# A perceiver kernel on eight cores: the first stage's start is interleaved anew, its pair sums share a bank, and the linear attention's bias rows load with its weights

## The chip, the cores and the metric

The kernel runs on one Trainium2 chip, on all 8 of its cores. The time is that of the slowest core, in microseconds on the device. Two cores compute each of the four batch elements; every core runs the same program.

## The reference

`x` is [4, 128, 128] and the context [4, 2048, 128]. Six residual layers follow each other. The change touches the first two:

```python
x = x + _L0_xattn_ref(ctx_1024, _layernorm(x), mask, ...)   # stage "xa"
x = x + _L0_attn_ref(_layernorm(x), ...)                    # stage "la"
x = x + _L0_ffn_ref(...)      # six layers of local attention and gated feed-forward
x = x + _L1_xattn_ref(...)    # two-way cross-attention with the context
x = x + _L1_attn_ref(...)     # causal linear attention
x = x + _L1_ffn_ref(...)      # mixture of experts
```

Stage xa: context and latents are layer-normed, each with its gain and bias (`ln_x_g`, `ln_x_b`, `ln_l_g`, `ln_l_b`). Queries come from the 128 latents (Wq, 16 heads of 64); keys and values from the 2048 context tokens and the 128 latents (Wkv). Queries and keys are RMS-normed per head, then a masked softmax over 2176 keys, values, and Wout. Stage la: linear attention with elu(.)+1 features, biases bq, bk, bv, and a feed-forward of 512.

## The kernel before

A program of its own for each engine, written by hand, with semaphores between them. In each engine the order is the order of the text. SP issues the loads.

**Stage xa, start.** The context lies in 16 token tiles of 128, loaded in four groups of four. VectorE measures each group (`measure`: mean and variance), GpSimd takes the power -1/2 (`power`, L439), VectorE standardises the four tiles into `z` (`prepare`, L819), TensorE turns them (`turn_context`, L585), ScalarE applies gain and bias on the way out of PSUM (`keep_context`, L767). All four groups go this way before the first projection. Between the turns TensorE runs matmuls whose result nobody reads (`stay_warm`, L633; 24 ahead of the latents' turn, then 1, 2, 2, 0). GpSimd takes all six roots first, then forms a bound on the normed tokens from the gain and bias rows (`bounds`, `below`, `bound`: L455 to L463), then fills (`shift`, `mask_rows`) and copies (`shift_T`) tables: L464 to L469.

**Stage xa, projection loop.** `batch(b)` runs over t: t = 0 is the query tile, 1 to 17 the key tiles. For each, TensorE projects 128 tokens onto 1024 columns (`project`, L521) into one of three pairs of banks; ScalarE squares (L704); VectorE sums per head (L828); GpSimd clamps the sum (L482); ScalarE takes the root (L708); VectorE inverts it (L832); GpSimd refines it in four small operations (L476 to L479); VectorE multiplies (`normalise`, L840); TensorE turns the result (`turn`, L533, three behind: LAG); ScalarE keeps it (L716, L719). `project(t)` for t >= 3 waits for `normalise(t-3)`, for t = 1 and 2 for the square of t-1.

**Stage xa, attention.** 8 pairs of heads p, each in 5 units c of up to four key tiles. `score(p, c)` (L572, L576), `exponent` (L736), `keep_prob` (L743, the high half of the probabilities in half precision), the low halves by VectorE (`keep_low`, L878, even head) and GpSimd (L499, odd head), and `gather` two units behind (BEHIND; L602): 24 matmuls that sum the tokens by probability, the even head in bank 6, the odd one in bank 7. Meanwhile `rough_score(p+1, .)` (L552) and `mask_part` (L864) find the next pair's maxima, `row_max`, `turn_shift` and `keep_shift` (L727) hand them to the next pair's first score. At c = 1 `normalise_gathered(p-1)` divides: VectorE the reciprocals of both sums (L883) and the odd head (L887), ScalarE the even one (`keep_gathered`, L747); the next pair's first `gather` waits for both. At c = 3 `turn_gathered` (L612) and `keep_out_turned` (L751, behind `keep_prob` of that unit), at c = 4 `value` (L619).

**Stage la.** The bias rows `row_k`, `row_v` (each spread to 128 partitions, 512 KB) are loaded at the head of SP's queue of this stage (L1034, L1035), ahead of the loads for the next stage; all other weights of this stage were loaded during stage xa. TensorE: keys (L1080), queries in two halves (L1067), `project_value(0)`, then query half 1, `sum_up(0)`, `project_value(1)` (L1062), `sum_up(1)`, `sum_up(2)` (L1075), four matmuls of `stay_warm` (L1054), then the products with the query features (L1100). VectorE: `keep_value`, `query_feature` (L1186), `keep_sums` (L1190), then the division (L1210 to L1212) of each of three groups.

## Time and profile before

| | us |
|---|---|
| median of 3 runs | 503.61 |
| the runs | 502.41, 503.61, 518.93 |
| the profiled execution's own time | 502.95 |
| its span (slowest core, core 3) | 501.1 |
| spans of cores 0 to 7 | 500.7, 496.1, 497.3, 501.1, 496.0, 495.5, 499.4, 496.8 |
| its stages on core 3: xa, la, all later ones | 0 to 220.6, 221.7 to 254.0, 254.9 to 501.1 |
| one pair of heads in stage xa (score to score, core 3) | 106.7 to 122.4 |
| busy: PE, DVE, ACT, POOL | 436.6, 307.7, 280.2, 178.1 |

The metric is the profiled execution's time, 1.85 us more than the span of its slowest core. Busy shares run over stages with different limits.

### The profile page before, as it was taken

To read this page: it belongs to the slowest core of one execution; us is meant where nothing else is said; L and a number is where in the kernel's file an instruction comes from. 1 tells how busy PE (TensorE), PEld (TensorE's weight loads), DVE (VectorE), ACT (ScalarE), POOL (GpSimd) and SP (SyncE) were. 2 spreads that over 40 slices of the span, in tenths; PEclk is the share of its full clock that TensorE was granted. 3 is DMA by queue.
4 is the path that set the end of the run, shared out by engine and by line. 5 is a ranking of instruction groups with operands and counts; after the bars stand their busy time and mean duration, and the time that the engine had idled before them with its cause. 6 is when DMAs were issued, how large, how long until landed. Compare 5 with 4: busy or idle time off the path is not lost. (4 is left out here: it accounts for less than half of the span.)

```text
span 501.1 us, 9417 instructions; the slowest of 8 cores (495.5 to 501.1 us)
## 1 busy us (share of the span) xinstructions
PE 436.6 (87%) x3570; PEld 327.0 (65%) x3570; DVE 307.7 (61%) x798; ACT 280.2 (56%) x487; POOL 178.1 (36%) x264
## 2 busy tenths in 40 slices
PE   6779997899999999978868988989989899896984
PEld 5535554677776777764744957849669487594764
DVE  2979887666776567233547558385593764932465
ACT  1346776667767677726326466475563755633512
POOL 1667674633433334320055043070440703500000
PEclk9899998799999999987999999999999999996999
DMA  4700570000000000018800046570340600000000
GB/s 121 178 2 1 155 88 0 2 3 1 2 3 3 1 1 1 3 51 233 273 1 0 1 136 150 139 225 2 95 133 0 216 12 0 3 1 1 1 0 6
DMA packets 25929, 28.13 MB, mean 56 GB/s; under 512 B 3834, under 2 KB 22556, under 8 KB 25116
## 3 DMA queue, kind: packets, MB, share of 16 engines
q1 hardware_dynamic: 25868, 27.53, 20.3%
q8 instruction: 28, 0.46, 0.4%
q14 instruction: 17, 0.14, 0.1%
q10 hardware_dynamic: 16, 0.00, 0.0%
HBM read 27.44 MB, written 0.07 MB: 55 GB/s over the span
## 5 line engine op out<-in xcount | busy, mean ns | idle before, releaser
L499 POOL TENSOR_TENSOR xa_p_T<-xa_prob,xa_p_T 128x512 f16<-128x512 f32 (+1 forms) x40 | 50.5, 1270 | 71.4 <-ACT xa_p_T L743 71.4
L736 ACT ACTIVATE xa_prob<-xa_bank,xa_gain 128x1024 f32<-128x1024 f32 (+1 forms) x40 | 42.9, 1073 | 31.8 <-PE xa_bank L576 24.3
L864 DVE CUSTOM_DVE_ANT_0 xa_w_q<-xa_bank,xa_pen 128x512 bf16<-128x512 f32 (+1 forms) x80 | 45.3, 606 | 22.7 <-PE xa_bank L552 22.7
L602 PE MATMUL xa_bank<-xa_x_halves,xa_p_T 128*128 128x129 f16 (+1 forms) x816 | 53.6, 221 | 3.2 <-ACT xa_o L747 3.2
L602 PEld LDWEIGHTS xa_bank<-xa_x_halves,xa_p_T 128*128 128x128 f16 x816 | 48.0, 98 | 11.4 <-issue 9.9
L878 DVE TENSOR_TENSOR xa_p_T<-xa_prob,xa_p_T 128x512 f16<-128x512 f32 (+1 forms) x40 | 32.1, 804 | 26.6 <-ACT xa_p_T L743 26.6
L576 PE MATMUL xa_bank<-xa_queries,xa_keys 64*128 64x128 f32 x544 | 43.0, 296 | 0.0
L576 PEld LDWEIGHTS xa_bank<-xa_queries,xa_keys 64*128 64x128 f32 x544 | 35.1, 195 | 8.0 <-issue 7.5
L521 PE MATMUL xa_bank<-xa_w_kv,xa_xn_T 128*128 128x512 f32 x68 | 33.7, 618 | 5.8 <-DVE xa_p_T L840 3.5
L743 ACT CAST xa_p_T<-xa_prob 128x1024 f16<-128x1024 f32 (+1 forms) x40 | 36.7, 917 | 1.3
L124 POOL TENSOR_TENSOR lt_ln_rstd<-lt_ln_var,g_mhalf 128x1 f32<-128x1 f32 x7 | 3.8, 548 | 86.6 <-DVE lt_ln_var L114 86.6
L704 ACT ACTIVATE xa_prob<-xa_bank 128x1024 f32<-128x1024 f32 x18 | 18.5, 1026 | 20.9 <-PE xa_bank L521 20.9
L1347 POOL TENSOR_TENSOR lt_t<-lt_raw,lt_rot 128x512 f32<-128x512 f32 x12 | 15.2, 1271 | 31.8 <-ACT lt_raw L1559 31.8
L1440 PE MATMUL lt_bank<-lt_v,lt_p_T 128*128 128x65 f32 x192 | 24.3, 275 | 1.4 <-ACT lt_p_T L1579 1.4
L533 PEld LDWEIGHTS xa_bank<-g_ident,xa_p_T 128*128 128x128 f32 x144 | 17.7, 148 | 11.9 <-issue 10.8
L1440 PEld LDWEIGHTS lt_bank<-lt_v,lt_p_T 128*128 128x128 f32 x192 | 22.9, 191 | 2.9 <-ACT lt_p_T L1579 2.8
L521 PEld LDWEIGHTS xa_bank<-xa_w_kv,xa_xn_T 128*128 128x128 f32 x68 | 11.5, 189 | 19.8 <-issue 8.1
L1378 PE MATMUL lt_bank<-g_lt_w_qkv,lt_xs_T 128*128 128x512 f32 x48 | 22.1, 600 | 1.6 <-ACT lt_sq L1555 1.0
L840 DVE TENSOR_TENSOR xa_p_T<-xa_bank,xa_rn 128x1024 f32<-128x1024 f32 x18 | 22.0, 1223 | 2.2 <-POOL xa_rn L479 0.4
L1543 ACT ACT_TABLE_LOAD x18 | 23.1, 1283 | 0.3
L1654 DVE TENSOR_REDUCE lt_bank<-lt_sq 128x8 f32<-128x512 f32 x24 | 15.4, 687 | 12.3 <-ACT lt_sq L1555 12.3
L533 PE MATMUL xa_bank<-g_ident,xa_p_T 128*128 128x128 f32 x144 | 20.1, 286 | 3.1 <-ACT xa_keys L719 3.1
(442 smaller groups left out, 1015.0 us busy)
## 6 DMA issues: line engine op xcount, KB each, us to landing
g_lt_w_qkv<-in_L_ffn_Wqkv_dram SPq DMA_DIRECT2D x6, 1536.0 KB
g_lt_w_o<-in_L_ffn_Wo_dram SPq DMA_DIRECT2D x6, 512.0 KB
g_lt_w<-in_L_ffn_W_dram SPq DMA_DIRECT2D x6, 341.0 KB
g_ctx_raw<-in_ctx_dram SPq DMA_DIRECT2D x4, 256.0 KB, 6.0
xa_w_kv<-in_L_xattn_Wkv_dram SPq DMA_DIRECT2D x2, 512.0 KB, 11.7
g_me_e<-in_L_ffn_ew_dram SPq DMA_DIRECT2D x2, 512.0 KB, 5.5
g_lt_gains<-in_L_ffn_gains_dram SPq DMA_DIRECT2D x6, 128.0 KB
g_lt_w<-in_L_ffn_W_dram SPq DMA_DIRECT2D x6, 128.0 KB
```

Source lines behind the costliest of these rows:

```text
L499: nc.gpsimd.tensor_tensor(p_T[:, u % RING, 1, 1, 0:n], prob[:, u % RING, 1, 0:n], p_T[:, u % RING, 0, 1, 0:n], ALU.subtract).then_inc(low_ ...
L521: mm = nc.tensor.matmul(bank[:, 2 * (t % LAG) + c, :], keys, w, start=True, stop=True)
L533: mm = nc.tensor.transpose(bank[:, 6 + half, c * P:(c + 1) * P], kn[:, t % 2, k * P:(k + 1) * P], ident[:])
L576: mm = nc.tensor.matmul(bank[:, sim_banks(u)[e], j * P:(j + 1) * P], keys[half(e), t, p, :], queries[half(e), p, :], start=False, stop=(j ...
L602: mm = nc.tensor.matmul(bank[:, 6 + e, 0:n], p_T[:, u % RING, p_half, e, j * P:(j + 1) * P], x_halves[:, t, x_half, 0:n], start=(t == 0 an ...
L736: nc.scalar.activation(prob[:, u % RING, :, 0:n], bank[:, first:first + 2, 0:n], ACT.Exp, bias=exp_bias, scale=unit).then_inc(exp_ready, 1)
L743: nc.scalar.copy(p_T[:, u % RING, 0, :, 0:n], prob[:, u % RING, :, 0:n]).then_inc(p_high, 1)
L864: nc.vector.tensor_tensor_reduce(out=unused[:, e, 0:n], in0=bank[:, rough_banks(p, c)[e], 0:n], in1=pen[:, lo:lo + n], scale=1.0, scalar=- ...
L878: nc.vector.tensor_tensor(p_T[:, u % RING, 1, 0, 0:n], prob[:, u % RING, 0, 0:n], p_T[:, u % RING, 0, 0, 0:n], ALU.subtract).then_inc(low_ ...
L1378: nc.tensor.matmul(bank[:, m, :], xs_T[:], w_qkv[:, u, first:first + WG], start=True, stop=True).then_inc(proj_ready, 1)
L1440: mm = nc.tensor.matmul(bank[:, OUT_BANK[grp][e], i * (DH + 1):(i + 1) * (DH + 1)], p_T[:, j, i, :], v[:, h, :], start=True, stop=True)
L1543: nc.scalar.activation(warm[:], ident[:, 0:1], function)
```

## The change

Stage xa, start. `project(0, 0)` and `project(0, 1)` stand between the turns of the context's groups 0, 1 and 2, and the fourth turn stands behind `project(0, 2)`; the matmuls of `stay_warm` between the turns are gone, and 16 stand ahead of the latents' turn where 24 stood. Groups 1 to 3 are standardised by ScalarE (`standardise`: scale and bias from two columns, `rstd` and the new `offset` = -mean x rstd, made by two small GpSimd operations each); VectorE keeps group 0 and the latents. ScalarE also makes the two signed parts of the bound (four Relu operations), which GpSimd no longer makes, and a second preload of the root's table follows them. GpSimd's fills and copies stand ahead of the second root, the bound between the fourth root and the fifth. VectorE forms `own_rows` ahead of the loop, `weigh_gains` behind the first head sum, and the latents' own gain and bias at t = 9. ScalarE writes the latents' turned tile at once into `xn_T`. Several buffers are laid over others (`lat_n`, `gain_rows`, `own_rows`, `over`, `mask_rows`, `maskb`, `mask_T`).

Stage xa, attention. The even and the odd head's sums of a pair lie in one bank, pairs alternate between banks 6 and 7; `gather` of pair p waits for the division of pair p-2. VectorE divides both heads in one multiplication of 128x256; ScalarE's `keep_gathered` is gone; `keep_out_turned` stands ahead of `keep_prob`.

Stage la. The rows `bk`, `bv` load with the other weights of the stage, at the end of that list, during stage xa. `project_value(1)` stands ahead of `sum_up(0)`, the four matmuls of `stay_warm` are gone, and VectorE's `query_feature(1)` stands ahead of the last two `keep_sums`.

```diff
-    WARM = (24, 1, 2, 2, 0)
+    WARM = 16
@@ GpSimd
+            root_of(1, latent)
             nc.gpsimd.memset(pen[:, CTX:KEYS], 0.0)
...
+            nc.gpsimd.memset(mask_rows, 1.0).then_inc(shift_set, 1)
+            root_of(2, slice(0, 4))
+            root_of(3, latent)
+            pool.wait_ge(signs_ready, 4)
+            own.link(nc.gpsimd.tensor_tensor(bounds[:], bounds[:], below[:], ALU.add))
+            root_of(4, slice(4, 8))
+            offset_of(4, slice(4, 8))
+            own.link(nc.gpsimd.tensor_tensor(bound[:], bounds[:, 0:2, :], bounds[:, 2:4, :], ALU.add))
...
+            for n, c in ((5, 2), (6, 3)):
+                root_of(n, slice(4 * c, 4 * c + 4))
+                offset_of(n, slice(4 * c, 4 * c + 4))
@@ TensorE, batch
                     if t < NT:
                         project(b, t)
+                    if t == EARLY:
+                        turn_context(3)
@@ TensorE, start
-            for c in range(4):
-                turn_context(c)
-                stay_warm(WARM[c + 1])
             for t in range(EARLY):
+                turn_context(t)
                 project(0, t)
+            turn_context(2)
             batch(B - 1)
@@ TensorE, gather
-                if c == 0 and p > 0:
-                    pe.wait_ge(o_even, p)
-                    pe.wait_ge(o_odd, p)
+                if c == 0 and p > 1:
+                    pe.wait_ge(o_ready, p - 1)
...
-                            mm = nc.tensor.matmul(bank[:, 6 + e, 0:n], ...
+                            mm = nc.tensor.matmul(sums_of(p)[:, e, 0:n], ...
@@ ScalarE
+            def standardise(c):
+                act.wait_ge(offset_ready, c)
+                for t in range(4 * c, 4 * c + 4):
+                    nc.scalar.activation(z[:, t, :], ctx_raw[:, t, :], ACT.Identity, bias=offset[:, t:t + 1], scale=rstd[:, t:t + 1]).then_inc(z_ready, 1)
...
-            for c in range(4):
-                keep_context(c)
+            keep_context(0)
+            standardise(1)
+            square(0, 0)
+            keep_context(1)
+            standardise(2)
+            square(0, 1)
+            square_root(0, 0)
+            keep_context(2)
+            standardise(3)
             batch(B - 1)
@@ VectorE, normalise_gathered
-                nc.vector.tensor_scalar(o[:, 1, :], bank[:, 7, 0:D], rsum[:, 1:2], None, ALU.mult).then_inc(o_odd, 1)
+                nc.vector.tensor_tensor(o[:], sums_of(p)[:, :, 0:D], rsum[:].unsqueeze(2).to_broadcast([P, 2, D]), ALU.mult).then_inc(o_ready, 1)
@@ stage la, SP
-            sp.dma_start(row_k[:], row(io["L0_attn_bk"])).then_inc(row_k_in, 16)
-            sp.dma_start(row_v[:], row(io["L0_attn_bv"])).then_inc(row_v_in, 16)
@@ stage la, TensorE
+            pe.wait_ge(qexp_ready, 1)
+            project_value(1)
             pe.wait_ge(ones_ready, 1)
             sum_up(0)
-            pe.wait_ge(qexp_ready, 1)
-            project_value(1)
             sum_up(1)
             sum_up(2)
-            stay_warm(WARM[1])
@@ stage la, VectorE
             keep_sums(0)
+            query_feature(1)
             keep_sums(1)
             keep_sums(2)
-            query_feature(1)
```

## Rows read from the trace of the kernel before

**Rows 1.** the cores view: span and mean granted TensorE clock of one core

```profile
core 3: 501.1 us, clock 0.964
```

**Rows 2.** the page's costliest groups: mean ns of one, idle before

```profile
L704 ACT ACTIVATE xa_prob<-xa_bank 128x1024 f32<-128x1024 f32 x18 | 18.5, 1026 | 20.9 <-PE xa_bank L521 20.9
L840 DVE TENSOR_TENSOR xa_p_T<-xa_bank,xa_rn 128x1024 f32<-128x1024 f32 x18 | 22.0, 1223 | 2.2 <-POOL xa_rn L479 0.4
```

**Rows 3.** timeline, TensorE, projections of the first, fourth and last token tile

```profile
22.41 3.08 PE L521 MATMUL xa_bank<-xa_w_q,xa_xn_T 128*128 128x512 f32 x4
...
32.54 1.98 PE L521 MATMUL xa_bank<-xa_w_kv,xa_xn_T 128*128 128x512 f32 x4 [0.86 <-DVE xa_p_T L840]
...
75.11 1.99 PE L521 MATMUL xa_bank<-xa_w_kv,xa_xn_T 128*128 128x512 f32 x4 [0.26 <-DVE xa_p_T L840]
```

**Rows 4.** timeline, GpSimd, from the first constant to the first head sums

```profile
19.82 1.49 POOL L455 TENSOR_SCALAR xa_keys<-xa_rows 128x512 f32<-128x512 f32 x1
...
23.27 1.30 POOL L459 TENSOR_TENSOR xa_keys<-xa_keys 128x516 f32<-128x516 f32 x1
...
26.88 0.20 POOL L464 MEMSET xa_shift<- 128x128 f32 x1
...
29.15 0.26 POOL L482 TENSOR_SCALAR xa_ss<-xa_ss 128x16 f32<-128x16 f32 x1
```

**Rows 5.** timeline of the start, several engines: start us, us, operation

```profile
7.90 7.16 PE L633 MATMUL xa_bank<-g_ident 128*128 128x128 f32 x48
...
13.71 1.04 POOL L439 TENSOR_TENSOR xa_rstd<-xa_ve,g_mhalf 128x4 f32<-128x4 f32 x1 [0.82 <-DVE xa_ve L814]
...
13.80 1.11 DVE L819 TENSOR_SCALAR xa_xn<-g_ctx_raw,xa_mv,xa_rstd 128x128 f32<-128x128 f32 x4
...
15.28 0.46 ACT L760 ACTIVATE xa_lat_T<-xa_bank,xa_cols 128x128 f32<-128x128 f32 x1 [6.45 <-PE xa_bank L644]
...
15.97 0.77 ACT L767 ACTIVATE xa_xn_T<-xa_bank,xa_cols 128x512 f32<-128x512 f32 x1
```

**Rows 6.** first stage's weight loads: issue, then us from issue to landing

```profile
L418 SPq DMA_DIRECT2D xa_w_q<-in_L_xattn_Wq_dram x1: 429/429/429, 6.4 to 6.4; - x1
...
DMA to landing us min/median/max: 8.5/8.5/8.5
...
xa_w_kv<-in_L_xattn_Wkv_dram SPq DMA_DIRECT2D x2, 512.0 KB, 11.7
```

**Rows 7.** windows view: PE, PEld, DVE, ACT, POOL busy, granted clock, DMA

```profile
22.00:26.00 4.00, 3.49 (x7) 1.42 (x6) 2.35 (x9) 1.25 (x2) 3.69 (x5) 0.65 0.07 12
```

**Rows 8.** timeline, second and third unit of a pair, and its end

```profile
113.68 0.35 DVE L887 TENSOR_SCALAR xa_o<-xa_bank,xa_rsum 128x128 f32<-128x128 f32 x1
...
114.53 1.53 PE L602 MATMUL xa_bank<-xa_x_halves,xa_p_T 128*128 128x129 f16 x24 [0.37 <-ACT xa_o L747]
...
119.89 0.47 ACT L751 ACTIVATE xa_o_T<-xa_bank,xa_bound 128x256 f32<-128x256 f32 x1
...
121.15 1.17 ACT L727 CAST xa_shift_T<-xa_bank 1x512 bf16<-1x512 f32 x2
```

**Rows 9.** timeline, the last pair's first sums on TensorE

```profile
207.80 1.53 PE L602 MATMUL xa_bank<-xa_x_halves,xa_p_T 128*128 128x129 f16 x24 [1.02 <-ACT xa_o L747]
```

**Rows 10.** timeline of the linear attention, core 3

```profile
224.54 3.75 PE L1080 MATMUL la_bank<-g_la_w_k,la_src_T 128*128 128x512 f32 x4 [0.51 <-ACT la_src_T L1134]
...
231.19 1.14 ACT L1143 ACTIVATE la_q_neg<-la_bank,la_col_nq 128x128 f32<-128x128 f32 x4 [0.84 <-PE la_bank L1067]
...
236.95 0.68 ACT L1151 ACTIVATE la_q_exp<-la_q_neg 128x512 f32<-128x512 f32 x1
...
238.19 0.73 DVE L1190 COPY la_kv<-la_bank 64x195 f32<-64x195 f32 x2 [0.77 <-PE la_bank L1075]
...
240.20 0.17 DVE L1210 TENSOR_SCALAR la_den<-la_bank 128x6 f32<-128x6 f32 x1 [0.68 <-PE la_bank L1100]
```

**Rows 11.** the same stage on core 0, first key addition

```profile
227.53 1.29 DVE L1176 TENSOR_TENSOR la_k_lin<-la_bank,la_row_k 128x512 f32<-128x512 f32 x2 [4.02 <-DMA la_row_k<-in_L_attn_bk_dram]
```

More of the change, by code:

```diff
@@ L147, in load @@
             sp.dma_start(self.rows[:, j, :], row(io["L0_attn_" + n])).then_inc(self.loaded, 16)
+        for w, n in ((self.row_k, "bk"), (self.row_v, "bv")):
+            sp.dma_start(w[:], row(io["L0_attn_" + n])).then_inc(self.loaded, 16)
 class TransformerWeights:
@@ L399, in half, with sums_of @@
             return slice(e * DH, (e + 1) * DH)
+        def sums_of(p):
+            return bank[:, 6 + p % 2, :].rearrange("p (e n) -> p e n", e=2)
         def maxima_at(p):
@@ L446, in affine_tokens, with root_of, offset_of @@
                 nc.gpsimd.tensor_tensor(xn[:, t, :], xn[:, t, :], own_rows[:, 1, :], ALU.add).then_inc(xn_ready, 1)
-            nc.gpsimd.memset(pen[:, CTX:KEYS], 0.0)
-            latent = slice(CT, CT + 1)
-            for n, tiles in enumerate((latent, slice(0, 4), latent, slice(4, 8), slice(8, 12), slice(12, 16))):
-                pool.wait_ge(var_ready, n + 1)
-                power(rstd[:, tiles], ve[:, tiles], g["mhalf"][:, 0:tiles.stop - tiles.start]).then_inc(rstd_ready, 1)
-            pool.wait_ge(affine_in, AFFINE_KEPT)
-            nc.gpsimd.tensor_scalar(bounds[:, :, 0:D], rows[:, 0:4, :], 0.0, None, ALU.max)
-            nc.gpsimd.tensor_scalar(bounds[:, :, D], cols[:, 0:4], 0.0, None, ALU.max)
-            nc.gpsimd.tensor_scalar(below[:, :, 0:D], rows[:, 0:4, :], 0.0, None, ALU.min)
-            own.link(nc.gpsimd.tensor_scalar(below[:, :, D], cols[:, 0:4], 0.0, None, ALU.min))
-            own.link(nc.gpsimd.tensor_tensor(bounds[:], bounds[:], below[:], ALU.subtract))
-            own.link(nc.gpsimd.tensor_tensor(bound[:], bounds[:, 0:2, :], bounds[:, 2:4, :], ALU.add))
-            own.link(nc.gpsimd.tensor_scalar(bound[:, 0, :], bound[:, 0, :], NORM_MAX, None, ALU.mult))
-            own.link(nc.gpsimd.tensor_tensor(bound[:, 1, :], bound[:, 0, :], bound[:, 1, :], ALU.add))
-            nc.gpsimd.tensor_scalar(bound[:, 1, :], bound[:, 1, :], 2.0 ** -10, 1e-30, ALU.mult, ALU.add).then_inc(bound_ready, 1)
+            def root_of(n, tiles):
+                pool.wait_ge(var_ready, n)
+                power(rstd[:, tiles], ve[:, tiles], g["mhalf"][:, 0:tiles.stop - tiles.start]).then_inc(rstd_ready, 1)
+            def offset_of(n, tiles):
+                pool.wait_ge(var_ready, n)
+                own.link(nc.gpsimd.tensor_scalar(down[:, tiles], mv[:, tiles, 0], -1.0, None, ALU.mult))
+                pool.wait_ge(rstd_ready, n)
+                nc.gpsimd.tensor_tensor(offset[:, tiles], down[:, tiles], rstd[:, tiles], ALU.mult).then_inc(offset_ready, 1)
+            latent = slice(CT, CT + 1)
+            root_of(1, latent)
+            nc.gpsimd.memset(pen[:, CTX:KEYS], 0.0)
             nc.gpsimd.memset(shift[:], 0.0).then_inc(shift_set, 1)
@@ L743, in keep_prob @@
                 nc.scalar.copy(p_T[:, u % RING, 0, :, 0:n], prob[:, u % RING, :, 0:n]).then_inc(p_high, 1)
-            def keep_gathered(p):
-                act.wait_ge(rsum_ready, p + 1)
-                nc.scalar.activation(o[:, 0, :], bank[:, 6, 0:D], ACT.Copy, scale=rsum[:, 0:1]).then_inc(o_even, 1)
             def keep_out_turned(p):
@@ L756, in _ @@
             nc.scalar.copy(rows[:, 0:4, :].rearrange("p a d -> p (a d)"), bank[:, 0, :]).then_inc(affine_in, 1)
-            nc.scalar.copy(gain_rows[:], bank[:, 1, 0:2 * P].rearrange("p (a d) -> p a d", a=2)[:, :, 0:DH]).then_inc(affine_in, 1)
+            nc.scalar.copy(gain_rows, bank[:, 1, 0:2 * P].rearrange("p (a d) -> p a d", a=2)[:, :, 0:DH]).then_inc(affine_in, 1)
             act.wait_ge(affine_in, AFFINE_KEPT)
+            for j, (into, sign) in enumerate(((bounds, 1.0), (below, -1.0))):
+                nc.scalar.activation(into[:, :, 0:D], rows[:, 0:4, :], ACT.Relu, scale=sign).then_inc(signs_ready, 1)
+                nc.scalar.activation(into[:, :, D], cols[:, 0:4], ACT.Relu, scale=sign).then_inc(signs_ready, 1)
+            preload(ACT.Sqrt)
             act.wait_ge(latT_turned, 1)
-            nc.scalar.activation(lat_T[:].rearrange("p b t -> p (b t)"), bank[:, 5, 0:N], ACT.Identity,
-                                 bias=cols[:, 3:4], scale=cols[:, 2:3]).then_inc(latT_ready, 1)
-            act.wait_ge(latT_ready, 1)
-            nc.scalar.copy(xn_T[:, CTX:KEYS], lat_T[:, 0, :]).then_inc(xnT_ready, 1)
+            nc.scalar.activation(xn_T[:, CTX:KEYS], bank[:, 5, 0:N], ACT.Identity,
+                                 bias=cols[:, 3:4], scale=cols[:, 2:3]).then_inc(xnT_ready, 1)
             def keep_context(c):
@@ L927, in attention @@
                         if t == 0:
-                            bound_tokens()
+                            weigh_gains()
+                        if t == AFFINE_AT:
+                            dve.wait_ge(latn_ready, 1)
+                            affine()
                         if MASK_AT <= t < MASK_AT + 4:
@@ L1124, in _ @@
             mm.then_inc(y_ready, 1)
-            stay_warm(WARM[3])
+            stay_warm(WARM[2])
         @block.scalar
```

91 lines of the change are left out of this document (45 added, 46 removed).

## The prediction

> **What bounds the kernel now.** I read first the spans: core 3 sets the time with 501.1 us at a mean granted clock of 0.964 [rows 1]. The profiled execution's own time is 502.95, so 1.85 lies around the span; it is 0.66 below the median of 503.61, and I sum against 502.95. Then the timeline of the start. The projection loop runs at TensorE's pace once it is going: the fourth projection starts at 32.54, the eighteenth at 75.11, so 42.57 / 14 = 3.04 us each, of which 1.98 is the projection itself and the rest the turn that goes with it [rows 3]. Nothing in the change makes this period shorter, so the start counts by one number alone: when the fourth projection begins. It began 0.86 us after TensorE fell idle, released by VectorE's first normalisation. Two things lay before that. ScalarE had nothing to square, since the first projection stood behind all four turns and began at 22.41 [rows 3]; its squares and the rest of its loop work (18 in all) waited 20.9 us for projections in total [rows 2]. And GpSimd, which must clamp each head sum before a root is taken, was making constants from 19.82 on and came to the first sum at 29.15 [rows 4]. In the attention I looked for waits of TensorE on the division, and in the linear attention for what VectorE's first division waits for.
>
> **The start: what moves.** The matmuls that keep TensorE busy ended at 7.90 + 7.16 = 15.06, and the latents' turn stood behind them [rows 5]. Sixteen instead of 24 end at 7.90 + 7.16 x 16/24 = 12.7. The latents' turn then waits for VectorE alone, and the first group's turn as before for the four standardised tiles, at 13.80 + 1.11 = 14.9 [rows 5]. That turn is four products of 7.16 / 48 = 0.15, so it ends at 15.6. The first projection can follow at once: its weights landed 8.5 us after an issue at 6.4, at 14.9 [rows 6]. The key weights, by the median of the two halves, land 11.7 after an issue just behind it, at 18.6 [rows 6], close to when the second projection asks for them (below, 19.0).
>
> From 15.65 on **ScalarE** carries the start, and its queue is a sum: three evictions of a turned group at 0.77 [rows 5] are 2.3; two squares at 1.03 [rows 2] are 2.1; one root and the hand-overs, my estimate, 0.4; and three groups of four standardised tiles. No row shows this operation (SBUF to SBUF, scale and bias both from columns). Four operations on 128x128 with one column took 1.14 [rows 10], that is 0.285 each, the lower end 1.14 a group; one alone with two columns took 0.46 [rows 5], the upper end 1.84. I take 0.46 for the first and 0.35 for the others, 1.5, between the two since these have two columns but follow each other. Three groups: 4.5 (3.4 to 5.5). Sum 2.3 + 2.1 + 0.4 + 4.5 = 9.3, to 24.9. The fourth turn then takes 0.6 of TensorE, and the fourth projection begins at 25.6.
>
> The Trainium skill speaks against moving this work ("ScalarE: Activation LUTs", What ACT_TABLE_LOAD costs): an ACTIVATE takes 186 ns plus 0.833 ns an element, each column operand adds about 93 ns, and neighbours overlap by 93. An estimate by that page is 0.48 + 3 x 0.39 = 1.64 us a group, 0.4 more for the three, and a gain of 8.2 in place of the 8.6 summed below.
>
> **GpSimd** must keep up. Fills and copies (part of 26.88 to 29.15 [rows 4]) move into its idle time ahead of the context. Its second pair of roots ended 0.82 before 13.71, at 12.9. Then the joined bound parts 1.30 [rows 4], the root of four columns 1.04 [rows 5], two small steps of about 0.3 each (the clamp is 0.26 [rows 4]): 15.9, and ScalarE asks at 16.4. The rest of the bound, 24.57 to 26.88 before [rows 4], is 2.3, to 18.2; two more roots with their offsets 2 x 1.64, 19.85 and 21.5. ScalarE asks at 19.7 and 23.4. So it fits, with almost nothing to spare at the second group. The first head sum is clamped by 21.8, its root follows at 22.4, the inverse, four refinements (1.2 in all) and the normalisation at 1.22 [rows 2] end at 25.4, just ahead of 25.6. What hides weigh_gains on VectorE is the wait for that root; the four new Relu and a possible table reload lie between 8.9 and 13 on an idle ScalarE (its next step came at 15.28 after 6.45 idle [rows 5]). GpSimd's new wait for the signed parts holds up the fourth group of roots behind it, but they are ready near 11.
>
> Gain 32.54 - 25.6 = 6.9. Off it: 0.5, since VectorE gets the latents' gain and bias inside the loop in one tile, and since some operation will meet the slow clock. The start gives **6.4** (bounds: 2.1 if three projections run at half clock, 3.3, and the groups take 1.84, 1.0 more; 7.5 with 1.14 a group).
>
> **The attention.** At c = 1 TensorE waited 0.37 for ScalarE's even head before it could gather [rows 8]. That wait goes, but what is late next is VectorE's mask, on which the rough score behind the gather depends. VectorE's division becomes 128x256 from PSUM: between 0.35, the 128x128 one [rows 8], and 1.22 for 128x1024 with the same spread operand [rows 2]; on the line between them 0.47. It delays the low half and the mask queued behind it by 0.12. At the pair's end ScalarE's chain decides (the two shift copies ended at 121.15 + 1.17 = 122.32, and the next score began there [rows 8]); the moved eviction of 0.47 [rows 8] stays in the chain, but fills the bubble between exponent and copy, some 0.15. Seven pairs at 0 to 0.1 gain: **0.3** (from -0.8 to 1.0). In the last pair no rough score stands between, ScalarE's half head was queued behind a copy, and TensorE waited 1.02 [rows 9]; nothing comes in its place but a later wait of 0.1: **0.9**.
>
> **The linear attention.** VectorE's first division started at 240.20, released by the products [rows 10]. They waited for the sums kept at 238.19 to 238.92 and for the second query feature behind these, and for four idle matmuls. With the new order the second values come 0.7 earlier and the query feature starts at 236.95 + 0.68 = 237.63 [rows 10], takes 0.7, two kept sums (0.73 [rows 10]) follow, to 239.1, and the first products are done by then. Division at 239.1 instead of 240.20: **1.1**. The bias rows: on core 3 the additions follow the half-clock key projection of 3.75 [rows 10], so their transfer costs nothing; on core 0 the first addition waited for the transfer, 4.02 [rows 11], and both ran 1.29 from 227.53, perhaps 0.5 late. I enter 0.2 for the slowest core, less 0.3 for the chance that without filling matmuls something there runs slower. Moving their 1 MB into stage xa costs SP two issues at the end of its list and nobody waits there.
>
> Sum: 6.4 + 0.3 + 0.9 + 1.1 - 0.1 = 8.6. 502.95 - 8.6 = 494.4; against the median, 503.61 - 8.6 = 495.0. I forecast **495**.
>
> **The rivals.**
> First, *the start gives half of it back*: the warm-up is shorter, the filling matmuls are gone, and TensorE has holes around 13 to 15 and after each turn. The granted clock was 0.65 in 22 to 26 [rows 7], between its levels of 1.2 and 2.4 GHz, and the first projection took 3.08 against 1.98 [rows 3]. Three projections on the path at 3.08 cost 3.3 more: 498.3. The Trainium skill's rule ("TensorE: Matmul & The Clock Gate", What's actually happening) is that the throttled state is the default and activity releases it; by that rule this is what taking fillers away does, and the trace agrees only in part, as the slow stretch came with all fillers in place. Against it: the projections themselves fill the time from 15.6 on.
> Second, *the linear attention speeds up too*: its key projection took 3.75 for what takes 1.98 at full clock. The stage now comes at another moment with its rows in place; if the clock holds, 1.8 there, 0.9 in the first query half, 0.5 from the rows: 491.8.
> Third, *it doesn't do what it says*: GpSimd and ScalarE, each now a single long chain, delay the first normalisation to about where it was; only the later terms stay: 501 to 503.
> Fourth, *slower*: the shared bank. If each of the 816 gathering matmuls (34 rounds of 24, 1.53 us a round [rows 8], 64 ns each) paid for alternating between two regions of one bank, 11 ns each would eat the gain (8.6 / 816) and 23 ns each would make it 2% slower; 30 ns would give 495 + 24 = 519. For it: no row shows the even and odd head in one bank. Against it: three products in a row already go to the same region at full pace.
>
> **How the numbers follow.** No change and a change of this kernel are told apart at about 2%, that is below 493.5 or above 513.7. Forecast 0.50 (its own range 493 to 497.5, a tenth of the whole below 493.5); first rival 0.20; second 0.20; third 0.06; fourth 0.04. Faster by over 2%: 0.20 + 0.10 = 0.30; slower 0.04; within 0.66. The range takes in the forecast, most of the first rival and most of the second: 491 to 499.5.
>
> **What would show it.** The fourth projection near 25.6, the first near 15.6, the third group's standardising near 23.4 to 24.9 on ScalarE with 0.35 to 0.46 each. A period of 3.0 to 3.1 in the loop. No wait on ScalarE ahead of a gather; a pair still at 15.6 us; a gather of 24 still at 1.53. In the linear attention the time from the second query half to the first division 1.1 shorter. I am wrong if the fourth projection comes after 28, if a pair is longer, or if GpSimd is what the second standardising waits for.

## The result, and the profile after

The changed kernel takes **489.9 us** (489.21, 489.84 and 489.97 are the runs that the comparison counts) against 503.18: a ratio of **0.9737**, 95% interval 0.9713 to 0.976, so 13.3 us less. On another chip it was 0.972 (0.9675 to 0.9765). The forecast was 495, its range 491 to 499.5: the direction is right, the gain is half as large again as I said, and the time lies 1.1 below the range.

The cores view after, the span and the mean granted clock of a core. Beside core 3 of before [rows 1], the slowest is now core 5:

```profile
core 3: 487.3 us, clock 0.976
core 4: 483.7 us, clock 0.986
core 5: 487.8 us, clock 0.973
```

The cores differ by 4.1 us within one execution, so I read each stage on all eight and take the mean. The table gives the time at which each mark begins, the mean of eight cores; each kernel was profiled twice (the second profile is an experiment below).

| mark, us | before, 1st / 2nd | after, 1st / 2nd | difference of the means |
|---|---|---|---|
| first projection begins | 20.89 / 21.54 | 15.44 / 15.91 | -5.5 |
| first score begins | 90.55 / 91.37 | 83.44 / 84.00 | -7.2 |
| last addition of stage xa | 218.07 / 219.34 | 208.98 / 209.52 | -9.5 |
| first division of stage la | 237.21 / 239.22 | 226.14 / 226.67 | -11.8 |
| last addition of stage la | 250.70 / 252.72 | 239.63 / 240.16 | -11.8 |
| span | 497.86 / 500.09 | 486.31 / 486.14 | -12.8 |

So the start gave 7.2, the pairs 2.2, the linear attention 2.4, and 0.9 more appears behind it, in stages whose code is unchanged.

**The start.** TensorE's timeline on core 5 of the changed kernel (start us, us, engine, line, operation, and in brackets the idle time before with what ended it):

```profile
15.17 0.66 PE L609 MATMUL xa_bank<-g_ident,xa_xn 128*128 128x128 f32 x4 [0.27 <-DVE xa_xn L852]
15.66 1.88 PE L545 MATMUL xa_bank<-xa_w_q,xa_xn_T 128*128 128x512 f32 x4
...
19.15 1.98 PE L545 MATMUL xa_bank<-xa_w_kv,xa_xn_T 128*128 128x512 f32 x4 [0.25 <-ACT xa_prob L727]
...
22.27 1.98 PE L545 MATMUL xa_bank<-xa_w_kv,xa_xn_T 128*128 128x512 f32 x4 [0.25 <-ACT xa_prob L727]
24.59 0.66 PE L609 MATMUL xa_bank<-g_ident,xa_xn 128*128 128x128 f32 x4 [0.34 <-ACT xa_xn L795]
25.11 1.98 PE L545 MATMUL xa_bank<-xa_w_kv,xa_xn_T 128*128 128x512 f32 x4
```

The first projection at 15.66 and the fourth at 25.11 answer to 22.41 and 32.54 [rows 3], and no projection takes 3.08 any more. ScalarE carries the start, as the sum had it; its third group of standardised tiles:

```profile
22.11 0.21 ACT L731 ACTIVATE xa_root<-xa_ss 128x16 f32<-128x16 f32 x1
22.22 0.78 ACT L788 ACTIVATE xa_xn_T<-xa_bank,xa_cols 128x512 f32<-128x512 f32 x1
22.88 1.66 ACT L795 ACTIVATE xa_xn<-g_ctx_raw,xa_offset,xa_rstd 128x128 f32<-128x128 f32 x4
24.43 1.02 ACT L727 ACTIVATE xa_prob<-xa_bank 128x1024 f32<-128x1024 f32 x1
```

The offset that the second group waits for was made by GpSimd at 19.06, before ScalarE asked at 19.66, and the first head sum was clamped at once where it had waited until 29.15 [rows 4]:

```profile
19.06 0.25 POOL L469 TENSOR_TENSOR xa_offset<-xa_down,xa_rstd 128x4 f32<-128x4 f32 x1
...
20.96 0.25 POOL L505 TENSOR_SCALAR xa_ss<-xa_ss 128x16 f32<-128x16 f32 x1
```

The windows view of the same core (length, then the busy time and count of PE, PEld, DVE, ACT and POOL, then the granted clock). Where before had 0.65 [rows 7], TensorE is now at 1.00, its level of 2.4 GHz:

```profile
18.00:22.00 4.00, 3.27 (x12) 1.51 (x12) 3.64 (x13) 4.00 (x8) 2.96 (x7) 1.00 0.73 199
22.00:26.00 4.00, 3.41 (x11) 1.59 (x11) 2.97 (x5) 4.00 (x10) 1.18 (x6) 1.00 0.00 0
```

And the page's two groups that answer to [rows 2]: squares wait 14.1 us for projections, not 20.9, while the normalisation is unchanged.

```profile
L727 ACT ACTIVATE xa_prob<-xa_bank 128x1024 f32<-128x1024 f32 x18 | 18.4, 1024 | 14.1 <-PE xa_bank L545 14.1
L873 DVE TENSOR_TENSOR xa_p_T<-xa_bank,xa_rn 128x1024 f32<-128x1024 f32 x18 | 22.0, 1222 | 1.9 <-POOL xa_rn L502 0.2
```

**A pair.** Core 5, TensorE and then VectorE. The gather that waited 0.37 for ScalarE [rows 8] starts at once. The next wait is 0.37 for VectorE's mask, just behind it. The division of both heads takes 0.42:

```profile
106.85 1.54 PE L625 MATMUL xa_bank<-xa_x_halves,xa_p_T 128*128 128x129 f16 x24
108.76 0.23 PE L576 MATMUL xa_bank<-xa_keys,xa_queries 64*128 64x128 bf16 x2 [0.37 <-DVE xa_mx L897]
```

```profile
106.44 0.42 DVE L920 TENSOR_TENSOR xa_o<-xa_bank,xa_rsum 128x256 f32<-128x256 f32 x1
106.79 0.69 DVE L911 TENSOR_TENSOR xa_p_T<-xa_prob,xa_p_T 128x512 f16<-128x512 f32 x1
107.40 0.68 DVE L897 CUSTOM_DVE_ANT_0 xa_w_q<-xa_bank,xa_pen 128x512 bf16<-128x512 f32 x1
```

From division to division a pair takes 15.49 where it took 15.63, on every core; the last pair 10.61 instead of 11.75.

**The linear attention.** Core 3 of the changed kernel had half clock there, as before [rows 10], core 5 did not. Key projection and, from VectorE's rows, first division on core 3:

```profile
213.58 3.75 PE L1109 MATMUL la_bank<-g_la_w_k,la_src_T 128*128 128x512 f32 x4 [0.51 <-ACT la_src_T L1162]
...
228.04 0.17 DVE L1236 TENSOR_SCALAR la_den<-la_bank 128x6 f32<-128x6 f32 x1
```

The same on core 5:

```profile
215.22 1.96 PE L1109 MATMUL la_bank<-g_la_w_k,la_src_T 128*128 128x512 f32 x4 [0.51 <-ACT la_src_T L1162]
...
226.89 0.17 DVE L1236 TENSOR_SCALAR la_den<-la_bank 128x6 f32<-128x6 f32 x1
```

From the last addition of stage xa to this division core 3 took 19.88 before and takes 18.68 now, both at half clock; core 5 takes 15.74. The slowest core of before had its half clock in both places, in the first pair (22.32 from the first score to the first division, where a core at full clock takes 20.47) and here; the slowest of after has it in the first pair, and then not in this stage but just behind it:

```profile
242.90:249.70 6.80, 5.53 (x12) 2.39 (x10) 2.44 (x5) 3.22 (x6) 4.11 (x6) 0.50 0.00 0
```

Slowest against slowest, the first score is 7.3 earlier (91.17 to 83.90), the pairs 1.9 shorter, this stretch 4.1 (19.88 to 15.74): 13.3, which is the whole difference of 501.1 to 487.8. From the division to the end both take 260.95, but by coincidence: core 5 loses 1.6 to the stretch shown (cores 0 to 4 of the same execution take 259.2 to 259.4), and gains as much further on, mostly near 450 us, where its half clock lasts 6.8 us and that of core 3 of before 10.2.

### The profile page after: what moved, and what is told of

Same layout as the page of the kernel before. It is cut to its first block and busy times, and to the rows that moved or that the text cites. A ratio compares the mean times of both kernels' runs of the same rounds, so it can differ in the third digit from the quotient of the medians.

```text
span 487.8 us, 9340 instructions; the slowest of 8 cores (483.7 to 487.8 us)
## 1 busy us (share of the span) xinstructions
PE 430.0 (88%) x3536; PEld 322.5 (66%) x3536; DVE 305.3 (63%) x786; ACT 283.1 (58%) x495; POOL 175.8 (36%) x266
## 5 line engine op out<-in xcount | busy, mean ns | idle before, releaser
L897 DVE CUSTOM_DVE_ANT_0 xa_w_q<-xa_bank,xa_pen 128x512 bf16<-128x512 f32 (+1 forms) x80 | 45.3, 606 | 20.9 <-PE xa_bank L576 20.9
L911 DVE TENSOR_TENSOR xa_p_T<-xa_prob,xa_p_T 128x512 f16<-128x512 f32 (+1 forms) x40 | 33.6, 841 | 25.2 <-ACT xa_p_T L766 25.2
L1373 POOL TENSOR_TENSOR lt_t<-lt_raw,lt_rot 128x512 f32<-128x512 f32 x12 | 15.3, 1271 | 32.7 <-ACT lt_raw L1585 32.7
L727 ACT ACTIVATE xa_prob<-xa_bank 128x1024 f32<-128x1024 f32 x18 | 18.4, 1024 | 14.1 <-PE xa_bank L545 14.1
L1404 PE MATMUL lt_bank<-g_lt_w_qkv,lt_xs_T 128*128 128x512 f32 x48 | 23.9, 640 | 1.2 <-ACT lt_sq L1581 0.7
L1466 PEld LDWEIGHTS lt_bank<-lt_v,lt_p_T 128*128 128x128 f32 x192 | 22.9, 191 | 2.9 <-ACT lt_p_T L1605 2.9
L1569 ACT ACT_TABLE_LOAD x18 | 23.1, 1283 | 0.3
L545 PEld LDWEIGHTS xa_bank<-xa_w_kv,xa_xn_T 128*128 128x128 f32 x68 | 11.5, 189 | 15.3 <-issue 8.1
```

The lines of the kernel that those rows point to most:

```text
L545: mm = nc.tensor.matmul(bank[:, 2 * (t % LAG) + c, :], keys, w, start=True, stop=True)
L897: nc.vector.tensor_tensor_reduce(out=unused[:, e, 0:n], in0=bank[:, rough_banks(p, c)[e], 0:n], in1=pen[:, lo:lo + n], scale=1.0, scalar=- ...
L911: nc.vector.tensor_tensor(p_T[:, u % RING, 1, 0, 0:n], prob[:, u % RING, 0, 0:n], p_T[:, u % RING, 0, 0, 0:n], ALU.subtract).then_inc(low_ ...
L1404: nc.tensor.matmul(bank[:, m, :], xs_T[:], w_qkv[:, u, first:first + WG], start=True, stop=True).then_inc(proj_ready, 1)
L1466: mm = nc.tensor.matmul(bank[:, OUT_BANK[grp][e], i * (DH + 1):(i + 1) * (DH + 1)], p_T[:, j, i, :], v[:, h, :], start=True, stop=True)
L1569: nc.scalar.activation(warm[:], ident[:, 0:1], function)
```

## The experiments

Times are ratios to the kernel before, on the same chip, with their intervals. Beside them stands the mean span over cores of the counted executions; the kernel before had 499.2 to 499.6 by that measure on each chip, the changed kernel 485.8 and 486.4, so differences of a few tenths say nothing. The diffs show the main lines of an edit, some in short form.

**The start alone**: pairs and linear attention as before.

```diff
-  sums_of(p)[:, e, 0:n]                    +  bank[:, 6 + e, 0:n]
-  query_feature(1); keep_sums(1 and 2)     +  keep_sums(1 and 2); query_feature(1)
-  w.row_k, w.row_v                         +  row_k, row_v loaded in stage la
```

> Both parts undone, only the changed start stays. Theory A: 503.2 - 6.7 (mean gain up to the last projection) = 496.5, minus some 0.4 up to the first score: 496. If the start were worth all of the surplus it would be 492. Theory B: the start shifts all later stages against the clock's stretches, so 494.5 with stretches of 6.8 at the end, 496.5 with 10.2.

0.9827 (0.9789 to 0.9864), mean span 490.4: 8.8 less. The first score stands at 82.9 on the mean core, 8.0 less than before, and the other 0.8 is spread over the later stages. In microseconds that is 494.5, less than theory A's 496; theory B had 494.5 too, but with stretches of 6.8 us near the end, and they are 10.2 on all cores. Neither theory holds as it stands.

**The linear attention undone**, all else as changed.

```diff
-  project_value(1); sum_up(0)              +  sum_up(0); project_value(1); stay_warm(4)
-  query_feature(1); keep_sums(1 and 2)     +  keep_sums(1 and 2); query_feature(1)
-  w.row_k, w.row_v                         +  row_k, row_v loaded in stage la
```

> The changed kernel with its linear-attention part undone: bias rows loaded in that stage, old order, four filling matmuls. The changed kernel took 489.9 us, the one before 503.2, so 4.7 more was gained than the 8.6 summed. Theory A (mis-sized terms): the linear attention is worth 2.0 and not 1.0, so this kernel takes 491.5 to 492.3, and from the stage's first to its end the cores need 1.2 to 2.7 us more. Theory B (clock and place): the terms were right and the rest comes from half-clock stretches in the unchanged stages, which were 10.2 us at about 450 in the kernel before and 6.8 in the changed one; then this kernel may land anywhere from 490.5 to 494 and its late stretches tell where.

0.9788 (0.975 to 0.9827), mean span 488.5. A core at full clock (core 7) needs 17.77 to the first division, one at half clock 19.88, so order, fillers and rows together are worth 2.0 and 1.2 there (theory A's size). But the extra 0.8 at full clock is the row's and not the order's. On core 7 `row_k` was issued at 211.2 and landed 4.6 later, at 215.9, and both key additions ran right then; without that wait they come 0.85 and 0.6 sooner behind the last addition of stage xa, as on core 5 of the changed kernel (below; 6.06 against 5.21 for the first):

```profile
215.90 1.29 DVE L1204 TENSOR_TENSOR la_k_lin<-la_bank,la_row_k 128x512 f32<-128x512 f32 x2 [2.27 <-PE la_bank L1108]
```

```profile
216.36 0.69 DVE L1203 TENSOR_TENSOR la_k_lin<-la_bank,g_la_row_k 128x512 f32<-128x512 f32 x1 [1.42 <-PE la_bank L1109]
```

Where rows came in time and the half clock ended at the same point of the stage, the old order with its fillers and the new one without differ by 1.20 each time: 19.88 and 18.68 (half clock up to 10.2 us long), 18.95 and 17.75 (core 0 of the second profile of before, core 6 of that of the changed kernel), 18.14 and 16.94 (cores 3 and 5 of the same two). The late stretches tell little for theory B: six of the eight cores have 6.8 us near 450, as the changed kernel, two have 10.2.

**The pairs undone**, all else as changed: a bank for each head, ScalarE divides the even one, the copy of the turned output behind that of the probabilities.

> The changed kernel with the attention part undone: even and odd sums in two banks, ScalarE divides the even head, the turned output is kept behind the probabilities. Theory A: a pair goes back from 15.49 to 15.63 us and TensorE waits 1.0 for ScalarE in the last pair: 489.9 + 7 x 0.14 + 1.0 = 491.9. Theory B: the pair and the last pair lengthen by the same, and the total differs from 491.9 by the clock alone, by up to 1.7 either way.

0.9783 (0.9748 to 0.9818), mean span 487.8. The pair is back at 15.63, the last at 11.73. In microseconds that is 492.3 for theory A's 491.9, too near to tell it from theory B.

The three parts add up in mean spans: the start alone 8.8, the pairs 490.4 - 488.5 = 1.9, the linear attention 490.4 - 487.8 = 2.6, together 13.3 of 13.4 (499.2 - 485.8).

**The bias rows late**: all as changed, but `row_k` and `row_v` loaded in stage la.

> The changed kernel, but the linear attention's bias rows load in that stage again, ahead of the next stage's weights. Theory A: where the key projection runs at half clock the additions wait for nothing (0 to 0.2), where it runs at full clock they wait 0.9 for the transfer; the slowest core's time rises by 0.2 to 0.9: 490.1 to 490.8. Rival: the 1 MB also takes bandwidth or a queue place that other loads need, and it is over 1 us.

0.9743 (0.9706 to 0.9779), mean span 486.2, where the changed kernel has 485.8. On five cores the key additions wait for no row. On cores 2, 4 and 7 they do, as in [rows 11], and at half clock, where theory A expected none; the division comes 0.5, 0.1 and 1.3 later there than the 18.68 of the changed kernel. Core 7:

```profile
215.94 1.40 DVE L1203 TENSOR_TENSOR la_k_lin<-la_bank,la_row_k 128x512 f32<-128x512 f32 x2 [3.51 <-DMA la_row_k<-in_L_attn_bk_dram]
```

**The fillers back**: `stay_warm(4)` again between the sums and the products.

> The changed kernel, with the four filling matmuls back between the sums of the linear attention and its products. Theory A (the reordering on VectorE and TensorE gives the 1.2 us at half clock and 2.0 at full clock between the residual and the first division, the fillers nothing): stage as in the changed kernel, 15.7 at full clock and 18.7 at half, ratio 0.973 to 0.975. Theory B (the fillers stood on the path of the products): four matmuls of 128x128, 0.6 to 1.2 us later, 16.3 to 16.9 and 19.3 to 19.9, ratio 0.975 to 0.977.

0.9691 (0.964 to 0.9743): the ratio can't tell, the kernel before ran slower beside it (up to 508.95). The stage can: 16.24 at full clock (core 6) where the changed kernel has 15.74, and 19.19 at half (core 4) where it has 18.68. That is theory B, a little under its 0.6. The fillers stood on the path and cost **0.5** of the 1.20; the order gives the other 0.7. The clock was no worse without them.

**The division one gather later.**

```diff
                         for k in maxima_at(p).get(c, ()):
                             mask_part(p + 1, k)
+                            if k == 3 and p > 0:
+                                normalise_gathered(p - 1)
```

> The changed kernel, with each pair's one division (of the sums by their totals) moved one gather later on VectorE, behind the fourth mask of the next pair, for all but the last pair. Theory A (the gather of the next pair waits 0.37 us for VectorE, and the division of 0.42 stands ahead of the mask it waits for): seven pairs shorter by up to 0.37 each, 2.6 us, so a ratio to the kernel before near 0.969 where the changed kernel has 0.974, and a pair near 15.1 to 15.4. Theory B (the mask chain is what paces the pair whatever stands ahead, or the turned output then comes late and TensorE waits for ScalarE instead): a pair stays at 15.49, ratio 0.974, or is longer by up to 0.4, ratio 0.979.

0.9719 (0.968 to 0.9758), and a pair of 15.49: theory B. On core 5 VectorE now idles where the division stood, and TensorE still waits 0.37:

```profile
106.28 0.69 DVE L911 TENSOR_TENSOR xa_p_T<-xa_prob,xa_p_T 128x512 f16<-128x512 f32 x1 [0.47 <-ACT xa_p_T L766]
106.89 0.68 DVE L897 CUSTOM_DVE_ANT_0 xa_w_q<-xa_bank,xa_pen 128x512 bf16<-128x512 f32 x1
```

So the larger division was never on the path. VectorE would have waited for ScalarE's copy anyway, and the mask stands behind the low half that needs that copy.

**The mask ahead of that low half**, which this points to.

```diff
                             mask_part(p + 1, k)
+                            if k == 3 and p > 0:
+                                keep_low(u - 1)
+                                normalise_gathered(p - 1)
...
-                    keep_low(u)
+                    if not (c == BEHIND - 1 and 0 < p < PAIRS - 1):
+                        keep_low(u)
```

> The changed kernel, with the low half of a pair's second probabilities, and its division, behind the fourth mask of the next pair on VectorE (moving the division alone left a pair at 15.49, since VectorE then waited 0.47 for ScalarE's copy and the mask came no earlier). Theory A (this mask is what the gather's successor waits 0.37 us for): a pair of 15.1 to 15.3, six or seven times 0.2 to 0.37, ratio 0.969 to 0.972. Theory B (ScalarE's chain of exponents, copies and shift copies sets the pair): 15.49 and 0.973 to 0.975, or longer, where the low half is now late for its gather.

0.9677 (0.9621 to 0.9732). A pair takes **15.05** on all cores, theory A and better than its 15.1 to 15.3. The mask now starts as soon as the rough score is there, and the rough score behind the gather waits for nothing (VectorE, then TensorE, core 5):

```profile
106.44 0.69 DVE L897 CUSTOM_DVE_ANT_0 xa_w_q<-xa_bank,xa_pen 128x512 bf16<-128x512 f32 x1 [0.63 <-PE xa_bank L576]
```

```profile
106.33 1.54 PE L625 MATMUL xa_bank<-xa_x_halves,xa_p_T 128*128 128x129 f16 x24
107.81 0.23 PE L576 MATMUL xa_bank<-xa_keys,xa_queries 64*128 64x128 bf16 x2
```

Both kernels on one chip, five rounds:

> The changed kernel once more, as the measure for the next run on the same chip. Both theories: a ratio of 0.971 to 0.976, as before, pairs of 15.49, half-clock stretches of 6.8 us on all cores near the end.

> The version with the fourth mask ahead of the second low half, beside the changed kernel on one chip. Theory A (a pair of 15.05 where it was 15.49 is time off the end, 2.4 us from the first score to the residual): a ratio 0.004 to 0.005 below that of the changed kernel. Theory B (what the pairs give is lost again behind them, in the half-clock stretches of the later stages): a ratio within 0.002 of it.

0.972 (0.9675 to 0.9765) against 0.968 (0.9635 to 0.9724). The two intervals overlap, since both carry the scatter of the kernel before. The mean spans are 486.4 and 483.5, and from first score to last addition the mean core takes 125.52 and 122.66. The gain of the pairs reaches the end: 2.9 us. This version is the fastest of the study.

**The copy of the turned output behind that of the probabilities**, the old order.

> The changed kernel, with the copy of the turned output on ScalarE behind the exponentials' copy of the same gather instead of ahead of it, as it stood in the kernel before. Theory A (the gather waits for VectorE's mask, so a copy of 0.47 us behind the exponentials' copy costs nothing): ratio 0.973 to 0.975, a pair 15.49. Theory B (the matmul with the output's weights waits for this copy and the gathers queue behind it): a pair 15.6 to 15.9, ratio 0.976 to 0.981.

0.9774 (0.9735 to 0.9814), a pair of 15.63, the last at 10.69. Theory B: the whole 0.14 of a pair comes from this swap and none from the shared bank. ScalarE's rows on core 5 show it. Here 107.42 to 110.88 + 1.17 = 112.05 is 4.63 from exponent to the end of the shift copies:

```profile
107.42 1.21 ACT L759 ACTIVATE xa_prob<-xa_bank,xa_gain 128x1024 f32<-128x1024 f32 x1 [1.43 <-PE xa_bank L600]
108.66 1.05 ACT L766 CAST xa_p_T<-xa_prob 128x1024 f16<-128x1024 f32 x1
109.61 0.47 ACT L770 ACTIVATE xa_o_T<-xa_bank,xa_bound 128x256 f32<-128x256 f32 x1
...
110.88 1.17 ACT L750 CAST xa_shift_T<-xa_bank 1x512 bf16<-1x512 f32 x2
```

In the changed kernel the same chain runs from 110.45 to 114.94, 4.49:

```profile
110.45 1.21 ACT L759 ACTIVATE xa_prob<-xa_bank,xa_gain 128x1024 f32<-128x1024 f32 x1 [1.43 <-PE xa_bank L600]
111.56 0.47 ACT L770 ACTIVATE xa_o_T<-xa_bank,xa_bound 128x256 f32<-128x256 f32 x1
111.92 1.04 ACT L766 CAST xa_p_T<-xa_prob 128x1024 f16<-128x1024 f32 x1
...
113.77 1.17 ACT L750 CAST xa_shift_T<-xa_bank 1x512 bf16<-1x512 f32 x2
```

The copy that needs the exponent's output starts 1.24 behind it when it follows directly, one with other data 1.11.

**All turns first again**: the four groups turned, standardised and evicted ahead of the first projection (on ScalarE too), the rest of the start as changed.

```diff
-            for t in range(EARLY):
-                turn_context(t)
-                project(0, t)
-            turn_context(2)
+            for c in range(4):
+                turn_context(c)
+            for t in range(EARLY):
+                project(0, t)
```

> The changed kernel, with all four turns of the context (and their standardising and evictions on ScalarE) ahead of the first projection again, the rest of the start as changed. Theory A (the first projection among the turns is what gains): first projection at 23.5 to 25, the fourth at 33 to 35, the last 7 to 9 later, ratio 0.989 to 0.993. Theory B (the start gained by its shorter warm-up and earlier constants, and the projections are paced by their own period from the standardising on): the last projection at most 3 later, ratio 0.976 to 0.980.

0.997 (0.9942 to 0.9999). Theory A, and worse than it said: the first score is 12.2 later than in the changed kernel. Between two turns TensorE now idles 2.4 us, its clock falls from the second turn on, and it is at 1.2 GHz just when the projections begin. All eight cores have 10 to 17 us of half clock here; how much of the 12.2 it makes, beside the order itself, wasn't separated. Timeline and windows of core 2:

```profile
16.74 0.66 PE L609 MATMUL xa_bank<-g_ident,xa_xn 128*128 128x128 f32 x4 [0.69 <-DVE xa_xn L849]
19.80 1.12 PE L609 MATMUL xa_bank<-g_ident,xa_xn 128*128 128x128 f32 x4 [2.41 <-ACT xa_xn L793]
...
27.75 3.62 PE L545 MATMUL xa_bank<-xa_w_q,xa_xn_T 128*128 128x512 f32 x4
```

```profile
24.00:28.00 4.00, 1.60 (x8) 1.20 (x7) 0.00 (x0) 2.32 (x6) 0.00 (x0) 0.50 0.00 0
...
36.00:40.00 4.00, 2.10 (x5) 0.68 (x4) 2.54 (x3) 1.88 (x3) 1.10 (x5) 1.00 0.00 0
```

This is the mechanism of my first rival, which did not come in the change but does here. The Trainium skill ("TensorE: Matmul & The Clock Gate", What's actually happening) has it that activity is what lifts the throttle; this trace agrees, the changed kernel's too: with projections among the turns none of 16 cores (two profiles) has half clock between 19 and 39 us, with the old fillers 10 of 16 had 3.4 to 6.8 us of it.

**Groups 1 to 3 standardised by VectorE** between its measurements, no offsets.

> The changed kernel, with groups 1 to 3 of the context standardised by VectorE between its measurements instead of by ScalarE, and their offsets left out on GpSimd. Theory A (ScalarE's 1.65 us a group and the wait for the offset are the reason why the second and third projections start where they do): VectorE takes 4 times 0.35 to 0.46, some 1.4 to 1.9 a group, in a queue that also measures, so the last projection comes 1 to 4 us later, ratio 0.976 to 0.982. Theory B (the turns and projections pace the loop, about 3.2 us a group of matmuls, and the standardising lies beside them): last projection within 0.5 us of 67.9, ratio 0.973 to 0.975.

0.9776 (0.9725 to 0.9826), the first score 4.4 later on the mean core. Theory A, and more than its 1 to 4. Part of it may be clock: every core has 3.4 to 6.8 us of half clock between 16 and 34 us. On core 5 TensorE's fourth projection waits for VectorE, which has been standardising:

```profile
30.39 1.98 PE L543 MATMUL xa_bank<-xa_w_kv,xa_xn_T 128*128 128x512 f32 x4 [1.75 <-DVE xa_p_T L868]
```

**GpSimd's constants behind the roots.**

> The changed kernel, with GpSimd's zeros, ones and the two copies of the shift matrix put back behind the roots and offsets of the context, the rest unchanged. Theory A (the constants gained by filling time in which GpSimd waited for loads; behind the roots they only delay what the mask rows and shifts serve, late in the start): the fourth projection still at 24 to 25.6 and a ratio within 0.002 of 0.974. Theory B (something early waits for them, such as the filling matmuls or the first turns behind them on TensorE): the first projection later by 2 to 6 us and a ratio of 0.978 to 0.986.

0.9735 (0.9696 to 0.9774). The ratio is theory A's, but the start is not unmoved. The first projection stays (15.8 on the mean core, 15.4 and 15.9 in the changed kernel), against theory B; the first clamp comes 2.0 later (22.9), the fourth projection 1.1 later (26.2, on five cores beyond theory A's 25.6) and the first score 0.9 later. The mean span is 487.5, 1.1 to 1.7 more. On core 6 ScalarE's first root waits for GpSimd, and the fourth turn for ScalarE:

```profile
23.70 0.22 ACT L731 ACTIVATE xa_root<-xa_ss 128x16 f32<-128x16 f32 x1 [1.16 <-POOL xa_ss L505]
```

```profile
26.17 0.66 PE L609 MATMUL xa_bank<-g_ident,xa_xn 128*128 128x128 f32 x4 [1.60 <-ACT xa_xn L795]
```

So the place of the constants is worth about 1 us of the start: GpSimd has as little to spare as the prediction said.

**The start undone**: the kernel before with the pairs and the new linear attention alone (bias rows late).

> The kernel before, with the pairs' shared bank and the new order of the linear attention (no filling matmuls) but without anything of the start; the rows of the biases stay late too, since there is no room for them beside the old start. Theory A (the three parts add up, and the start alone is worth 8.8 us of the mean span, as the kernel with the start alone had it): 1.9 for the pairs and 2.2 to 2.6 for the linear attention, so a ratio of 0.990 to 0.993 and a last projection near 74.6 as before. Theory B (part of what the start alone showed is a shorter stretch of half clock later on, which any part may give): a ratio of 0.985 to 0.989.

0.9883 (0.9806 to 0.996), which fits both theories. By mean span, 494.9 against 499.6, the two parts give 4.7 without the new start and 4.5 (1.9 + 2.6) with it. Theory A is the nearer in size. But these 4.7 are not all gained in the two parts: from the last addition of stage la to the end the mean core takes 1.1 less than before, with 6.8 us of half clock near 450 on all cores, and that is theory B's mechanism.

**The kernel before, profiled again.**

> The kernel before, profiled a second time. Theory A (the profiled execution of before had a start some 1 us shorter than its executions have on average, since its mean span was 497.9 where their mean is 499.2 to 499.6): a last projection at 75.2 to 76 in the mean of the cores instead of 74.57, and a mean span near 499. Theory B (the executions differ later, in the stretches of half clock behind the pairs): a last projection within 0.3 of 74.57, and the difference behind 218.

Its spans have a mean of 500.1 (499.2 to 499.6 over all executions), and the first profile's 497.9 was a fortunate one. Part of the 2.2 between them lies in the start (first score 0.8 later), part behind: 0.5 in the pairs, 0.7 ahead of the first division, 0.2 later. Neither theory alone. On core 2 both key additions of stage la ran only when the row was there, 4.82 after VectorE fell idle; the second line is the division:

```profile
229.28 1.29 DVE L1176 TENSOR_TENSOR la_k_lin<-la_bank,la_row_k 128x512 f32<-128x512 f32 x2 [4.82 <-DMA la_row_k<-in_L_attn_bk_dram]
...
243.83 0.17 DVE L1210 TENSOR_SCALAR la_den<-la_bank 128x6 f32<-128x6 f32 x1 [0.68 <-PE la_bank L1100]
```

That core took 23.1 from the last addition of stage xa to its division, against 19.88 on cores whose rows came in time. Not all of the 3.3 is the row: a second stretch of half clock, 232.7 to 239.6, followed the wait.

## Why the prediction was wrong

The main terms had the right sign and were too small, and two things stood in the sum at nothing or almost nothing: where the half clock falls, and when the rows land. By the steps of the prediction:

**The linear attention: 1.0 entered (1.1 for the new order, 0.2 for the rows, less 0.3 for missing fillers), 2.4 measured on the mean core, 4.1 on the slowest.** This is the step that failed most. The order itself was priced well: "Division at 239.1 instead of 240.20", 1.1, against 1.20 with the fillers' 0.5 inside it, at every clock at which it can be compared. What failed is that the sum took the half clock of core 3 as given. The slowest core of after has none in the stage, which is another 2.9 (18.68 to 15.74). That was my second rival, priced at 2.7 (1.8 and 0.9) and given 0.20 as an alternative to the forecast and not as something to add to it; and it held only in part, as the half clock came back behind the stage and took 1.6. On the mean core the 1.2 beyond the order is rows in time and less half clock; how it divides between the two isn't shown.

**The start: 6.4 entered, 7.2 to 8.0 measured by the first score.** The chain was the one described: the first projection at 15.66 (15.6), the fourth at 25.11 on core 5 and at 25.50 on core 3 (25.6), the loop at 3.05 ((67.83 - 25.11) / 14), GpSimd just in time. One end missed without cost: the 16 filling matmuls ended at 14.79 on core 5, not at 12.7, still ahead of the tiles that the first turn waits for. One price was low: four standardised tiles take 1.65, not 1.5. An estimate by the Trainium skill ("ScalarE: Activation LUTs", What ACT_TABLE_LOAD costs) had been 1.64, and the trace agrees. The term that was mis-sized is the 0.5 taken off for the slow clock and the latents' step. On the mean core the fourth projection came 6.8 earlier (31.8 to 25.0), almost the whole 6.9, and another 0.5 was gained between it and the first score, where the slow stretch of before is gone: a gain, where I had only a loss.

**The pairs: 0.3 entered, 0.8 measured** (0.14 in each of six intervals). My row was right, a bubble of some 0.15 that the moved copy fills. I then set against it a delay by VectorE's larger division, which isn't there: with the division moved away, a pair stays at 15.49. The last pair gave 1.14 for 0.9.

**Its small terms.** Fillers: a loss of 0.3 entered for taking them away, none seen; their 0.5 on the path is part of the 1.20. Rows: 0.2 entered; nothing on most cores, 0.8 on a core at full clock, and up to 3.3 together with the half clock behind it on one whose row came late.

**Behind the changed stages: nothing entered, 0.9 measured.** In the start alone every core has a stretch of 10.2 us at half clock near 448, in the version with the new linear attention too (the pairs undone) one of 6.8. Windows of core 0 of these two:

```profile
450.00:454.00 4.00, 4.00 (x6) 1.45 (x5) 1.38 (x2) 0.47 (x2) 0.00 (x0) 0.50 0.00 0
```

```profile
450.00:454.00 4.00, 4.00 (x19) 2.36 (x18) 3.08 (x7) 0.10 (x1) 0.00 (x0) 0.95 0.00 0
```

From the end of stage la to the end of the kernel that is 246.92 against 246.02 on the mean core. What decides this wasn't settled, and it is not the linear attention alone: undone, with the new pairs in place, it left six of eight cores at 6.8. Two more things blur the 0.9 in the two profiles of the changed kernel: three of 16 cores have a stretch just behind stage la, 1.6 each, and in the first profile cores 6 and 7 ran 33 us from 453 on at a granted clock of 0.81.

The other rivals: the first gave no loss here, the third (nothing happens) and the fourth (the shared bank is slow) are refuted, as a gather of 24 takes 1.54 where it took 1.53 [rows 8].

## What to carry to other kernels

Sum a change on the mean of the cores and on more than one execution, and let the rivals that don't exclude each other be added. Before a difference is put down to an order, compare at the same clock and with the same transfers landed: here 2.0 was 1.2 and a late row. A stretch of half clock that leaves a stage may only have moved: look behind the stage too. An operation that grew larger costs nothing if its engine would wait for something else straight after it: look one wait further, and move the thing that is waited for, as the mask here (2.9 us), not the thing that stands beside it.

## What the hardware showed unexpectedly

The kernel before differs between two profiled executions by 2.2 us of mean span, in stretches of half clock and in transfers that come late. With all turns first, gaps of 2.4 us between short turns were followed by half clock, which lasted on core 2 through the first two projections (3.62 and 3.63 instead of 1.98). On three of 16 cores of the changed kernel a stretch of half clock stood just behind stage la and none in it. Two heads accumulating in one bank cost nothing: 1.54 for a gather of 24, where two banks had 1.53.
